# When a weight ring gives up a slot for context keys, and where context products stand in a Perceiver block

### Which function is being tuned?

```python
x = x + latent_attention(x, ctx)        # layer 0
x = x + oscillator(x)                   # gated second-order linear recurrence
x = x + bit_ffn(x)                      # 512 -> 2048 -> 512, weights rounded to -1, 0, 1
x = x + cross_attention(x, ctx)         # layer 1: k = ctx @ Wk, v = ctx @ Wv do not need x
x = x + linear_attention(x)
x = x + experts(x)                      # 8 experts, each on all rows, weighted by a top-2 gate
```

### What does the change do?

`ctx_k` takes its slot after `ffn2_1` and no longer before the `os_bc` units; `os_bc7` to `ffn2_1` each get the slot that was released one place earlier. The copy of the first block of keys moves in ScalarE's program from before the parameter exponentials to after the second magnitude pass. Of the two context parts behind the selector products, one now stands after the first pair of value transposes and one between the two selector products. The last unit, `ex7_d1`, is loaded in two halves of 512 KB, and TensorE starts on it when the first half is there.

```diff
-LOADS = ([..., "ca_ctx", "ca_k", "ctx_k"] + [f"os_bc{n}" for n in range(16)] + [f"ffn1_{n}" for n in range(4)]
-         + ["os_g0", "os_g1", "ffn2_0", "ffn2_1", "ffn2_2", "os_o0", "os_o1", "ffn2_3", "ca_v", "ctx_v"]
+LOADS = ([..., "ca_ctx", "ca_k"] + [f"os_bc{n}" for n in range(16)] + [f"ffn1_{n}" for n in range(4)]
+         + ["os_g0", "os_g1", "ffn2_0", "ffn2_1", "ctx_k", "ffn2_2", "os_o0", "os_o1", "ffn2_3", "ca_v", "ctx_v"]
...
+HALVED = ("la_ctx", "ex7_d1")
...
-        if name == "la_ctx":
-            sp.dma_start(slot[:, 0:UNIT // 2], source[:, 0:UNIT // 2]).then_inc(self.m.ctx_half, 16)
+        if name in HALVED:
+            sp.dma_start(slot[:, 0:UNIT // 2], source[:, 0:UNIT // 2]).then_inc(self.m.first_half, 16)
             slot, source = slot[:, UNIT // 2:], source[:, UNIT // 2:]
         sp.dma_start(slot, source).then_inc(self.loaded[self.slot[name]], 16)
... oscillator, tensor: value transposes and selector products
             last.then_inc(v_turned, 1)
+            if kk == 0:
+                m.context_parts(pe, 1)
         pe.wait_ge(compact_ready, 6)
         for n, (bank, which) in enumerate(((SEL_W, 1), (SEL_A, 0))):
             pe.matmul(ps[:, bank, :], chosen[:, which, :], flat(spread_rows[:, which]), start=True, stop=True).then_inc(sel_done, 1)
-        m.context_parts(pe, 2)
+            if n == 0:
+                m.context_parts(pe, 1)
... oscillator, scalar
         norm.scalar_columns(act, 1)
-        m.context_copy(act, 0)
         act.wait_ge(projected, 1)
...
         m.magnitudes(act, 0, 1)
+        m.context_copy(act, 0)
         act.wait_ge(run_ready, 5)
... experts, tensor
-                ring.wait(pe, name)
+                if name in HALVED:
+                    pe.wait_ge(m.first_half, 32)
+                else:
+                    ring.wait(pe, name)
                 for n in range(2 * part, 2 * part + 2):
+                    if name in HALVED and n == NF - 1:
+                        ring.wait(pe, name)
```

More of the change, by code:

```diff
@@ L34 @@
 WORK_SLOTS = 3
-LOADS = (["la_ctx", "la_k", "la_q", "la_v", "la_o", "os_v0", "os_v1", "ca_ctx", "ca_k", "ctx_k"] + [f"os_bc{n}" for n in range(16)] + [f"ffn1_{n}" for n in range(4)]
-         + ["os_g0", "os_g1", "ffn2_0", "ffn2_1", "ffn2_2", "os_o0", "os_o1", "ffn2_3", "ca_v", "ctx_v"]
+LOADS = (["la_ctx", "la_k", "la_q", "la_v", "la_o", "os_v0", "os_v1", "ca_ctx", "ca_k"] + [f"os_bc{n}" for n in range(16)] + [f"ffn1_{n}" for n in range(4)]
+         + ["os_g0", "os_g1", "ffn2_0", "ffn2_1", "ctx_k", "ffn2_2", "os_o0", "os_o1", "ffn2_3", "ca_v", "ctx_v"]
          + ["ca_q", "ca_o", "li_q", "li_k", "li_v", "li_o"]
@@ L294, in tensor @@
         pe.wait_ge(m.consts, 16)
-        pe.wait_ge(m.ctx_half, 16)
+        pe.wait_ge(m.first_half, 16)
         ring.wait(pe, "la_ctx")
@@ L463, in vector @@
             if t == 0:
-                dve.wait_ge(m.ctx_half, 16)
+                dve.wait_ge(m.first_half, 16)
             if t == KC // 2:
@@ L1773, in __init__ @@
         self.ps = whole.enter_context(nc.psum_tensor("ps", [P, 8, 512], F32))
-        (self.consts, self.x_loaded, self.x_ready, self.ctx_half, self.quantized, self.params_loaded, self.ffn_done, self.stored,
+        (self.consts, self.x_loaded, self.x_ready, self.first_half, self.quantized, self.params_loaded, self.ffn_done, self.stored,
          self.rope_loaded, self.ctx_turned, self.ffn_hidden, self.constants_loaded) = (
-            self.sem(n) for n in ("consts", "x_loaded", "x_ready", "ctx_half", "quantized", "params_loaded", "ffn_done", "stored",
+            self.sem(n) for n in ("consts", "x_loaded", "x_ready", "first_half", "quantized", "params_loaded", "ffn_done", "stored",
                                    "rope_loaded", "ctx_turned", "ffn_hidden", "constants_loaded"))
```

### What does the profiler show before the change?

How to read it: one execution, slowest core, us unless ns; L and a number is a source line. 1 busy time by engine, 2 the same in 40 slices (tenths; PEclk the granted TensorE clock), 3 DMA queues, 4 the chain that set the end, 5 groups by cost and what they waited for, 6 DMA issues and landing times.

```text
span 305.6 us, 4441 instructions; the slowest of 8 cores (301.7 to 305.6 us)
## 1 busy us (share of the span) xinstructions
PE 275.8 (90%) x1762; PEld 121.7 (40%) x1762; DVE 168.2 (55%) x398; ACT 132.4 (43%) x254; POOL 0.6 (0%) x6
## 2 busy tenths in 40 slices
PE   8799999999999978989788788999999999996764
PEld 3543444753333336554334545533333333331222
DVE  0875447388999969789746743554532332331221
ACT  1411234389757868999978542341011011010110
POOL 0000000000000000000000000000000000000000
PEclk9999999997999999999999999999999999999999
DMA  7999999987399999999999999999999999999991
GB/s 209 327 328 343 351 339 337 339 308 278 116 278 323 343 335 343 344 345 313 372 330 351 317 323 327 354 335 347 352 334 351 338 344 335 329 323 358 334 350 33
DMA packets 14139, 97.27 MB, mean 318 GB/s; under 512 B 1595, under 2 KB 1979, under 8 KB 2598
## 3 DMA queue, kind: packets, MB, share of 16 engines
q1 hardware_dynamic: 14118, 96.98, 94.0%
HBM read 96.85 MB, written 0.13 MB: 317 GB/s over the span
## 4 chain that ended last, share of the span: by engine, by line
PE 57%; DMA 19%; ACT 12%; DVE 8%; issue 3%; SPq 0%; DVEq 0%
DMA ring<-in_weights 17%; PE ps L1576 14%; PE ps L1601 6%; PE ps L337 5%; PE ps L317 5%; PE ps L701 5%; PE ps L213 4%; PE ps L1931 2%; PE ps L245 2%; DMA ring<-in_la_ctx 2%; ACT work L1339 2%; ACT ring L1904 2%; ACT ring L1893 1%; ACT L182 1%; PE ps L725 1%
## 5 line engine op out<-in xcount | busy, mean ns | idle before, releaser
L1576 PE MATMUL ps<-ring,work 128*64 128x512 f32 x216 | 49.2, 595 | 2.4 <-DMA ring<-in_weights 1.9
L1655 ACT COPY work<-ps 128x512 f32<-128x512 f32 x8 | 4.7, 587 | 75.4 <-PE ps L1585 75.4
L1931 PE MATMUL ps<-ring 128*128 128x512 f32 x64 | 31.5, 631 | 0.0
L701 PE MATMUL ps<-ring,work 128*64 128x512 f32 x128 | 28.2, 595 | 0.0
L1576 PEld LDWEIGHTS ps<-ring,work 128*64 128x64 f32 x216 | 14.7, 136 | 29.6 <-issue 24.2
L1601 PE MATMUL ps<-ring,work 128*64 128x512 f32 x88 | 20.2, 595 | 2.7 <-DMA ring<-in_weights 2.7
L213 PE MATMUL ps<-ring,work 128*64 128x256 f32 (+1 forms) x128 | 13.8, 357 | 5.0 <-DMA ring<-in_weights 1.5
L1712 DVE TENSOR_SCALAR work<-ps 128x512 f32<-128x512 f32 x8 | 5.5, 690 | 22.9 <-PE ps L1576 22.9
L1931 PEld LDWEIGHTS ps<-ring 128*128 128x128 f32 x64 | 11.7, 195 | 13.7 <-issue 13.6
L701 PEld LDWEIGHTS ps<-ring,work 128*64 128x64 f32 x128 | 8.9, 138 | 18.5 <-issue 18.5
L1710 DVE TENSOR_SCALAR work<-ps 128x512 f32<-128x512 f32 x7 | 4.8, 692 | 20.6 <-PE ps L1576 20.5
(11 more groups left out here) (375 smaller groups left out, 420.2 us busy)
## 6 DMA issues: line engine op xcount, KB each, us to landing
ring<-in_weights SPq DMA_DIRECT2D x81, 1024.0 KB, 23.1
work<-in_weights SPq DMA_DIRECT2D x9, 1024.0 KB, 21.5
ring<-in_la_ctx SPq DMA_DIRECT2D x2, 512.0 KB, 6.7
work<-in_rope SPq DMA_DIRECT2D x1, 512.0 KB, 10.4
vectors<-in_vectors SPq DMA_DIRECT2D x1, 219.5 KB, 7.5
work<-in_table SPq DMA_DIRECT2D x1, 192.0 KB
work<-in_expert_b SPq DMA_DIRECT2D x1, 192.0 KB
x_rows<-in_x SPq DMA_DIRECT2D x1, 128.0 KB, 7.8
```

The costliest lines, as they stand in the source:

```text
L701: last = pe.matmul(ps[64 * half:64 * half + 64, BC[j % 2], :], value[:, KC * kh + c, :], ring.unit(name)[:, c, :], start=kh == 0 and c == ...
L1576: last = pe.matmul(out[64 * half:64 * half + 64, :], (xt if centred else xn)[:, c, :], ring.unit(name)[:, 2 * (c % 2) + half, :], start=ce ...
L1931: last = pe.matmul(out, lhs, rhs, start=c == 0, stop=c == KC - 1)
```

### How long did it take before?

| | before |
|---|---|
| time, median of 3 runs | 308.25 us (307.86 to 309.96) |
| the profiled execution's own time | 307.43 us |
| its span, slowest core (core 5) | 305.6 us |
| spans of the other cores | 301.7 to 304.8 us |
| mean granted TensorE clock, cores 0 to 7 | 0.994 0.998 0.994 0.999 0.994 0.992 0.994 0.999 |
| PE / DVE / ACT busy | 275.8 (90%) / 168.2 (55%) / 132.4 (43%) us |
| DMA read | 96.85 MB, 317 GB/s over the span, q1 at 94.0% of 16 engines |

### What was expected?

The prediction took how early the weight stream runs to bound the kernel. It summed 3.1 us (extra unit), 0.6 (earlier projections) and 0.4 (halves) to 4.1 us, giving 304.2 us, range 302.4 to 307.2.

### Faster or slower?

Change in run time: -1.3%.

| | before | changed |
|---|---|---|
| time, median (4 runs each, same chip) | 309.09 us (307.86 to 309.96) | 305.19 us (304.85 to 307.3) |
| profiled execution's own time | 307.43 us | 305.18 us |
| its slowest span | 305.6 us (core 5) | 303.4 us (core 2) |
| spans of the other cores | 301.7 to 304.8 us | 298.4 to 303.3 us |

The ratio is 0.9872 with a 95% interval of 0.9835 to 0.991: 3.9 us, or 1.3%, faster.

A forecast was written before the change was run, and what follows sets the result against it.

The forecast's parts named there:

- The stream bounds the kernel, and 3.1 us gained early carry to the end: Whole kernel: DMA is busy nearly all the time; from ffn2_2 on its share stays near 1, so 3.1 us reach the end.
- The unit fills the hole from 75.4 to 82 us: Before the first oscillator projections release slots: 5.8 us of idle transfer time, of which one more unit fills 3.1 us.
- The quarters in the gaps start the projections earlier, 0.6 us: TensorE's two context quarters, 72 to 75.4 us: moved into gaps, projections and releases up to 1.7 us earlier, counted as 0.6.
- Halves of the last unit save the wait of 0.4 us: End of the experts: TensorE's wait for the last unit, 1.5 - 1.1 = 0.4 us, is taken away by halves.
- TensorE can use it, by shorter waits for the gate weights and in the experts: Gate weights 2.4 us, expert units at least 2.7 + 1.5 us: at least 4.2 us of late waits can shrink.
- The late copy of the keys costs nothing: ScalarE: moving its copy of the keys was thought to cost its path nothing.
- The way to a slower kernel: Oscillator: late key copy holds up turn(2), or low clock lasts into projections; later releases, about 309.5 us; over 1% slower 0.05.

### Why was the prediction right, and which of its steps missed?

The change made the kernel 3.9 us faster (309.09 to 305.19 us, ratio 0.987); 4.1 us were forecast, 308.25 to 304.2. The main cause is the slot: the context keys no longer hold one of the 17 ring slots while nothing is in it, one more 1 MB unit of weights goes out early, and the weight stream, which sets the end, loses less time. In a later series on another chip, on the cores at full clock, the kernel before took 307.6 us and the whole change 304.5 us. With the slot taken late and the key copy moved, and nothing else, it took 304.6 us; with everything but the late slot 306.7 us. So the slot is worth 2.2 us on top of the rest, and 3.0 us together with the copy.

- **"The stream bounds the kernel, and 3.1 us gained early carry to the end": right.** The idle transfer time around 58 to 84 us fell by 3.0 us on the mean of the cores (5.1 to 2.1), and the spans by 3.0 us with the late slot and the copy alone. DMA's share on core 0 is 0.99 to 1.01 in every window from 90 to 270 us in both kernels. A hold-up of 2.35 us put on TensorE before the experts cost only about 0.5 us (give or take 1.0), so it is the stream that sets the end.
- **"The unit fills the hole from 75.4 to 82 us": wrong, the step that failed.** I had read one core, and the one whose TensorE clock had fallen to 0.51. On core 0 there were two holes, a DMA share of 0.54 at 67 to 72 us and of 0.47 at 77.5 to 82 us. The unit filled the first one (0.97 after); the second stayed (0.56). The first waits for the release of the two value units, and the unit that now takes the slot of `la_o` goes out before it; behind that release two units can go as before, so the second hole comes again. The size was right because a unit is 3.1 us of stream in either hole (1.05 MB at 336 GB/s). On core 5 itself the second hole shrank too (share 0.11, then 0.71), in an execution in which its clock did not fall there; on the seven others the mean share of that window did not rise (0.66, then 0.59), so the unit did not fill it there.
- **"The quarters in the gaps start the projections earlier, 0.6 us": wrong on every core whose clock was full.** From the norm's transposes to the first projection it took 10.30 us before and 10.44 us after, 0.14 us more: TensorE had no gap there, as the second transposes and selector products followed one another. The 3.4 us for two quarters of key products at a clock of 0.51 were a matter of that one core; core 0 did them in 1.98 us. With the order changed alone the hole was unchanged (share 0.51 on core 0), and the cores at full clock took 304.2 us against 304.0 us. That the order protects the clock was not shown: in all traces together a fall to about 0.5 came on two of 24 cores with the old order and on none of 56 with the new one, too few to tell.
- **"Halves of the last unit save the wait of 0.4 us": not shown.** The last two units run as one group of 3.67 us, where there were two of 1.95 us with 0.38 us between them on core 0. But with the late slot and the copy alone, and the last unit in one piece, three of the four cores at full clock ran them as one group too. In the spans the rest of the change gave 0.9 us (give or take 0.5) without the slot and 0.1 us (give or take 0.7) on top of it; how much of that is the halves was not tried apart.
- **"TensorE can use it, by shorter waits for the gate weights and in the experts": right on the mean of the cores.** The wait for the gate weights went from 1.5 us on the mean (up to 2.5 us) to nothing in the trace after, and the waits for units after 270 us from 7.1 to 6.1 us. The gate stage carried more of it than the experts. Core 0 alone would mislead: its late waits grew from 6.3 to 7.3 us, as its gate wait of 2.5 us was gone.
- **"The late copy of the keys costs nothing": right as far as the trace shows.** Behind the new place of the copy, the gate products start 40.6 us after the norm's transposes on core 0; the least before was 40.4 us, and 0.14 us of this is the order.

So the total came out near because its one large term, 3.1 us, held in size, though in another hole; the two small ones (0.6 and 0.4 us) are not borne out by a measured time. That the total came within 0.2 us is partly luck: in the later series the same change gave 3.1 us. The two traced executions differ by 2.2 us (307.43 and 305.18). What brought the further 0.8 us between the medians stays open. The way to a slower kernel, in which the late copy holds up the transposes of the oscillator's third block, didn't come about.

### What carries over to other kernels?

In a ring of buffers whose stream is the bound, look for slots that are held without content: moving such a slot behind the first hole of the stream was worth 2.2 to 3.0 us here, up to one unit's transfer time (3.1 us). Before naming the hole, write down which release each load waits for, and read the transfer share on several cores: the slowest core may have a hole of its own. Where the stream sets the end, time on the compute path counts little: here 2.35 us more of it before the experts cost about 0.5 us.

### What did the runs show of the hardware?

For a few microseconds a core can move more than the 334 GB/s that core 0 had from 90 to 110 us. First core 0, then core 1 before the change, 72 to 75 us (columns as in the windows above):

```profile
72.00:75.00 3.00, 3.00 (x9) 0.93 (x9) 2.45 (x7) 2.97 (x10) 0.00 (x0) 1.00 0.89 284
...
72.00:75.00 3.00, 3.00 (x9) 1.02 (x10) 2.79 (x8) 2.97 (x9) 0.00 (x0) 1.00 1.01 423
```

Core 1 streams at 423 GB/s while its neighbour is at 284, together 707 GB/s. The Trainium skill, "HBM Reference", Specifications, says that the two cores of a pair share about 716 GB/s and that a core streaming alone gets about 425. The 423 GB/s come up to that, though the neighbour wasn't idle. The pair's sum was 707 GB/s here and 740 GB/s (330 + 410) at 81 to 84 us, so the measured rate goes a little above the stated one over 3 us, while over 20 us with both cores busy a core had 334 GB/s rather than its half of 358. It would follow that a hole costs less than its length, as the pair makes up for some of it, but this wasn't tried, and at 81 to 84 us core 1 was as fast (410 GB/s) with its neighbour's engines fully busy.

The first projection of the oscillator started 11.92 us after the norm's transposes on one core and 10.30 us on seven, in one and the same execution: TensorE's granted clock was 0.52 at 72 to 75 us on that core alone, which is the lower of its two levels (1.2 of 2.4 GHz). It had been 1.00 from 67 to 72 us, with TensorE busy for 4.76 of those 5 us.
